# Attention with feed-forward on one core: key halves copied from GpSimd's DMA queue, high and low parts of shared buffers kept together, x and the weights split and moved one slot ahead

## The chip, the cores and the metric

The kernel runs on one core of a Trainium2 chip. The metric is the device time of one execution in microseconds (us), lower is better. The engines are TensorE (PE in the rows; its weight loads are PEld), VectorE (DVE), ScalarE (ACT), GpSimd (POOL) and SyncE (SP, which only issues DMAs here). Each runs its own list of instructions in order and waits on semaphores.

## What is computed

The input x is 8 batches of 1024 tokens with 256 features. It passes a self-attention block with 16 heads of width 64, then a gated feed-forward block; each has a layer normalisation in front and behind and a residual.

```python
q = einsum('bsd,hpd->bhsp', LN(x), q_w) + q_b      # k and v alike
attn = softmax(einsum('bhqp,bhkp->bhqk', q, k) / sqrt(64), axis=2)   # over the queries
ctx = einsum('bhqk,bhkp->bqhp', attn, v)
x = x + LN(ctx.reshape(B, S, 1024) @ l_w.T + l_b)
xr, xk = mixes of LN(x) and LN(x) of the token before, by mu_r, mu_k
x = x + LN(sigmoid(xr @ W_r) * (relu(xk @ W_k)**2 @ W_v))
```

Softmax runs over the queries (axis 2), so each key has a sum of its own, and the reciprocal of that sum can be multiplied into the key's row of v.

## The kernel before

**Numbers as pairs.** Most products keep 32-bit precision by splitting each operand into a high and a low part (`*_hi`, `*_lo`) and adding three products. ScalarE or VectorE makes the high part by a copy to fp32r, and GpSimd or VectorE makes the low part by a subtraction. Two products with 64 rows each run side by side in the two halves of the TensorE array. So an operand is often wanted in the other 64 partitions too, and a DMA copies it there: `move_w` for the weights, `move_xn` for the normalised x, `move_k` for the keys.

**Slots.** The unit of work is a slot: one pair of heads of one batch, 64 slots in all (slots 0 to 7 are batch 0, and so on). For each of 8 key tiles `kt` and each of the 2 heads, TensorE computes scores (`score0`, `score1`), VectorE takes the negated maximum (`neg_max`), ScalarE the exponential with its sum (`e_ring`, `e_sum`), VectorE the reciprocal (`e_inv`), GpSimd the scaled v (`v_scaled` out of `v_pair`), and TensorE adds the key tile's part to `context`. All engines run scores two tiles ahead of the context products. In slot i TensorE runs four groups: scores of tile 2g+2, context of tiles 2g and 2g+1, scores of tile 2g+3, and then a piece of side work. In the last group the scores are those of tiles 0 and 1 of slot i+1.

**Side work.** `first_side`, `second_side` and `third_side` compute queries and keys of slot i+1 (four units, numbered 0 to 3 in `QK`) and the value projection of one 128-token tile of the next batch (`own_v(1)`, then `own_v(0)`), two 12-product units at a time. `fourth_side` does the rest: feed-forward products of an earlier tile, a transpose of x, the output projection, and `feed_v`. Not all slots have all of this: batch 0 (slots 0 to 7) has no output projection and no feed-forward (`depth` 0), slots 8 to 11 start these one by one, and the slots of the last batch (56 to 63) have no value projection (`pre` is false), so that their output projection stands in `third_side`. After slot 63 eight short stages finish the last eight tiles (`last_slot`).

**The way of v.** The value projection of a tile goes from PSUM through `v_out` (VectorE, `in_v`) to DRAM (`store_v`), one DMA for each of `own_v(1)` and `own_v(0)`. At the end of slot i SyncE waits until both have landed and then starts `load_v(i + 1)`, which brings the v of the next slot into `v_pair`:

```python
if s.more:
    if s.pre:
        sp.wait_ge(v_out_dma, s.i * 32 + 48)
    load_v(s.i + 1, 1 - s.par)
```

GpSimd's first `v_scaled` of slot i+1 waits for it, and so do TensorE's first context products of slot i+1.

**The way of x and the weights.** VectorE splits the transposed tile of x in slot i (`in_split`), SyncE moves it (`move_xn`), and the second and third side work of slot i use it. The projections of the next batch's first slot need the last of these moves, and they stand in `first_side` of the last slot of each batch (slots 7, 15, 23 and so on, `p == 7`). `split_w(i + 2)` is the last thing that GpSimd does in slot i, behind two `v_scaled`, and `move_w(i + 2)` opens SyncE's part of slot i+1. SyncE's order in a slot is `move_w`, `load_x`, `load_context`, `load_w`, `move_xn`, `move_k` of unit 0, `load_residual`, two `store_v`, `move_k` of unit 3, `load_v`.

Of the kernel before, what the change touches and what calls it, by code (L numbers as in the profile page):

```python
# [11 lines left out]
P = 128  # L12
# [4 lines left out]
def attention_ffn_block(nc, x, wqk, bqk, wv, vb, wl, lb, ffn, mu, out, v_scr, c_scr):  # L17
# [23 lines left out]
    W_Q = (slice(0, P), slice(Dh, Dh + P))  # L41
# [8 lines left out]
    with ExitStack() as ctx:  # L50
# [11 lines left out]
        xt_hi, xt_lo = (sb(f"xt_{m}", [P, 2, DC, 2, HALF], F32R) for m in ("hi", "lo"))  # L62

        q_hi, q_lo = sb("q_hi", [P, 2, 2, HALF], F32R), sb("q_lo", [P, 2, 2, HALF], F32R)
        k_parts = "hi lo x_hi x_lo".split()
        k_first = {m: sb(f"k_{m}_first", [P, HALF], F32R) for m in k_parts}
        k_last = {m: sb(f"k_{m}_last", [P, HALF], F32R) for m in k_parts}
# [9 lines left out]
        w_hi, w_lo = sb("w_hi", [P, DC, 2, W_COLS], F32R), sb("w_lo", [P, DC, 2, W_COLS], F32R)  # L77
        x_n = sb("x_n", [P, D])
        xn_hi, xn_lo = sb("xn_hi", [P, DC, 2, P], F32R), sb("xn_lo", [P, DC, 2, P], F32R)
# [29 lines left out]
        def sems(names):  # L109
# [48 lines left out]
            "sp": ((xt_dma, 64), (v_out_dma, 16), (c_out_dma, 16), (out_dma, 16)),  # L158
# [37 lines left out]
        V_ORDER = (1, 0)  # L196

# [15 lines left out]
        class Slot:  # L213


            def __init__(self, i, b, p, par, odd, last=False, high_rows=False, depth=4, pre=True, xt=True, w=True,
                         qk=True, more=True):
                self.i, self.b, self.p, self.par, self.r = i, b, p, par, int(high_rows)
                self.xt_now, self.xt_later = odd ^ last, 1 - odd
                self.b_next = b + 1 if last else b  # L220
                self.opening = depth == 0 and not last
                self.pre, self.xt, self.w, self.qk, self.more = pre, xt, w, qk, more
                self.out, self.post, self.ffn, self.fin = (depth >= d for d in (1, 2, 3, 4))

        def walk(fori, first_tiles, slot, last_slot):

            def batch(b, odd, depth=4, xt_last=True):
                with fori(0, 2) as q:
                    for par in range(2):
                        slot(Slot(b * 8 + q * 2 + par, b, q * 2 + par, par, odd, depth=depth))  # L230
                for p in range(4, KT):
                    slot(Slot(b * 8 + p, b, p, p % 2, odd, last=p == 7, high_rows=True, depth=depth,
                              xt=p < 7 or xt_last))
# [3 lines left out]
            for p in range(KT):  # L237
                slot(Slot(8 + p, 1, p, p % 2, 1, last=p == 7, high_rows=p >= 4, depth=min(p + 1, 4)))
# [34 lines left out]
        def k_tile(part, par, c):  # L273
            return (k_last if c else k_first)[part][:, :]

        def q_tile(part, par, c):
            return (q_hi if part == "hi" else q_lo)[:, par, c, :]
# [5 lines left out]
        def first_split(t):  # L283

            return (q_hi[:, :, :, :], q_lo[:, :, :, :]) if t < 4 else (xt_hi[:, 1], xt_lo[:, 1])
# [21 lines left out]
        def context_parts(odd):  # L307

            if odd:
                return [t[:, B % 2, 0, :, :].rearrange("p s (g c) -> p (s g) c", c=P) for t in (xt_hi, xt_lo)]  # L310
# [6 lines left out]
        def _(sp):  # L317
# [21 lines left out]
            def load_w(n, pair):  # L339
                sp.wait_ge(w_lo_done, n + 1)  # L340
                sp.sem_inc(sp_passed, 1)
                sp.dma_start(w_raw[:, :, 0:P], wqk[pair][:, :, 0:P]).then_inc(w_raw_dma, 16)
                sp.dma_start(w_raw[:, :, P:P + Dh], wqk[pair][:, :, 0:Dh]).then_inc(w_raw_dma, 16)
                sp.dma_start(w_raw[:, :, W_K], wqk[pair][:, :, P:2 * P]).then_inc(w_raw_dma, 16)
# [11 lines left out]
            def move_w(n):  # L356
                sp.wait_ge(w_lo_done, n + 2)
                sp.sem_inc(sp_passed, 1)
                for part in (w_hi, w_lo):
                    swap_rows(part[:, :, 1, :], part[:, :, 0, :], w_other_dma)  # L360

            def move_xn(j, r, buf, t):
                sp.wait_ge(xn_step, xn_at(j, "low"))
                sp.sem_inc(sp_passed, 1)
                for dst, src in ((xt_hi, xn_hi), (xt_lo, xn_lo)):
                    for other in range(2):
# [977 lines left out]
```

## Time and profile before

| | |
|---|---|
| time, median of 3 runs | 2970.85 us (2967.43 to 2975.26) |
| the profiled execution | 2971.09 us, its span 2969.0 us |
| busy share of the span | PE 92%, DVE 73%, ACT 58%, POOL 36% |
| mean granted TensorE clock | 0.959 of full speed |

The span runs from the first to the last instruction of the one profiled execution, and 2.1 us of its time lie around it. A busy share says how much of the span an engine was at work. The granted clock is the share of TensorE's full clock (2.4 GHz) that the chip allowed; 0.5 is 1.2 GHz.

### The profile page before, as it was taken

The numbers are of one execution on the slowest core, as the hardware profiler recorded it, in microseconds if no ns is written. First come the engines' busy times: TensorE is split into PE (matmuls) and PEld (weight loads), VectorE is DVE, ScalarE is ACT, GpSimd is POOL, SyncE is SP. The second block draws the span as 40 slices with busy tenths as digits, with TensorE's granted clock in tenths as the row PEclk, the third lists the DMA queues.
The fourth block names the chain that finished last, engine by engine and source line by source line (L and its number), as shares of the span: only waits on it lengthen the run. The fifth ranks groups of instructions, "written<-read, shape, count | busy, mean of one in ns | idle before, by whom it ended". The sixth has DMA issues, their size and how long they took to land.

```text
span 2969.0 us, 59765 instructions
## 1 busy us (share of the span) xinstructions
PE 2718.6 (92%) x18176; PEld 1704.7 (57%) x18176; DVE 2161.0 (73%) x3444; ACT 1728.6 (58%) x3030; POOL 1079.7 (36%) x1534
## 2 busy tenths in 40 slices
PE   5999989999999999999999999999999999999644
PEld 4554455665666556665656566666566655555444
DVE  3555556787778868886788778778788877777555
ACT  2666656665666656665666656666566666666211
POOL 1222223343334433443444334334333443333232
PEclk9999999999999999999999999999999999999766
DMA  8344334443444444444444434444444443333110
GB/s 216 92 111 107 99 97 128 126 120 102 133 122 114 114 124 116 124 116 120 113 118 127 127 105 116 129 126 113 108 133 123 116 109 106 97 96 87 47 43 20
DMA packets 378705, 329.56 MB, mean 111 GB/s; under 512 B 47712, under 2 KB 326368, under 8 KB 378336
## 3 DMA queue, kind: packets, MB, share of 16 engines
q1 hardware_dynamic: 302688, 284.69, 35.8%
q10 hardware_dynamic: 75776, 41.95, 5.2%
q8 instruction: 115, 1.88, 0.3%
q14 instruction: 126, 1.03, 0.1%
HBM read 108.41 MB, written 75.50 MB: 62 GB/s over the span
## 4 chain that ended last, share of the span: by engine, by line
PE 65%; DMA 10%; DVE 7%; SPq 7%; issue 6%; POOL 4%; ACT 1%; POOLq 0%; DVEq 0%; ACTq 0%
PE context L1147 23%; PE score L1137 18%; PE side L1114 16%; DMA v_pair<-v_scr 6%; PE side L1083 5%; PE context L1083 3%; DVE neg_max L844 2%; DMA w_lo<-w_lo 2%; SPq L354 2%; SPq L383 2%; POOL k_lo_last L483 2%; POOL w_lo L483 1%; SPq L382 1%; DVE mix L887 1%; DMA v_scr<-v_out 1%
## 5 line engine op out<-in xcount | busy, mean ns | idle before, releaser
L654 ACT ACTIVATE e_ring<-score,neg_max 128x1024 f32<-128x1024 f32 x1024 | 1137.7, 1113 | 874.9 <-DVE neg_max L844 862.6
L844 DVE TENSOR_REDUCE neg_max<-score 128x1 f32<-128x1024 f32 x1024 | 1216.3, 1215 | 453.8 <-PE score L1137 447.6
L1147 PE MATMUL context<-e_ring,v_scaled 128*64 128x512 f32 x4096 | 953.7, 608 | 18.2 <-POOL v_scaled L515 18.2
L1147 PEld LDWEIGHTS context<-e_ring,v_scaled 128*64 128x64 f32 x4096 | 275.6, 138 | 565.4 <-issue 473.1
L515 POOL TENSOR_TENSOR v_scaled<-v_pair,e_inv 128x128 f32<-128x128 f32 x512 | 201.6, 399 | 874.7 <-DVE e_inv L848 674.4
L1114 PE MATMUL side<-xt_hi,w_hi 64*128 64x512 f32 x1024 | 301.2, 411 | 63.9 <-DMA w_lo<-w_lo 24.1
L1114 PE MATMUL side<-xt_lo,w_hi 64*128 64x512 f32 x1024 | 293.9, 399 | 0.0
L1114 PE MATMUL side<-xt_hi,w_lo 64*128 64x512 f32 x1024 | 293.6, 398 | 0.0
L641 ACT ACTIVATE qk_f<-side,qk_bias 128x512 f32<-128x512 f32 x256 | 175.3, 685 | 136.7 <-PE side L1114 116.7
L1137 PE MATMUL score<-q_hi,k_hi_first 64*128 64x512 f32 x512 | 227.8, 445 | 16.9 <-ACT e_ring L654 15.1
L1137 PE MATMUL score<-q_hi,k_x_hi_first 64*128 64x512 f32 x512 | 228.3, 446 | 1.2 <-ACT e_ring L654 0.7
L1137 PE MATMUL score<-q_hi,k_hi_last 64*128 64x512 f32 x512 | 214.2, 418 | 3.8 <-ACT e_ring L654 3.8
L1137 PE MATMUL score<-q_hi,k_x_hi_last 64*128 64x512 f32 x512 | 214.2, 418 | 0.2 <-ACT e_ring L654 0.2
L1137 PE MATMUL score<-q_hi,k_lo_first 64*128 64x512 f32 x512 | 202.4, 395 | 0.0
L1137 PE MATMUL score<-q_lo,k_hi_first 64*128 64x512 f32 x512 | 202.3, 395 | 0.0
L1137 PE MATMUL score<-q_lo,k_x_hi_first 64*128 64x512 f32 x512 | 202.3, 395 | 0.0
L1137 PE MATMUL score<-q_hi,k_x_lo_first 64*128 64x512 f32 x512 | 202.1, 395 | 0.0
L1137 PE MATMUL score<-q_lo,k_hi_last 64*128 64x512 f32 x512 | 200.0, 391 | 0.0
L1114 PEld LDWEIGHTS side<-xt_hi,w_hi 64*128 64x128 f32 x1024 | 142.0, 191 | 100.9 <-issue 75.2
L1137 PE MATMUL score<-q_lo,k_x_hi_last 64*128 64x512 f32 x512 | 199.9, 390 | 0.0
L489 POOL TENSOR_TENSOR var_eps<-mean_var,eps 128x1 f32<-128x1 f32 x248 | 47.1, 190 | 419.8 <-DVE mean_var L810 419.4
L1137 PE MATMUL score<-q_hi,k_x_lo_last 64*128 64x512 f32 x512 | 199.1, 389 | 0.0
(177 smaller groups left out, 6607.1 us busy)
## 6 DMA issues: line engine op xcount, KB each, us to landing
v_pair<-v_scr SPq DMA_DIRECT2D x64, 512.0 KB, 5.1
c_scr<-c_out ACTq DMA_DIRECT2D x64, 512.0 KB, 4.6
c_lo<-c_scr SPq DMA_DIRECT2D x60, 512.0 KB, 3.8
v_scr<-v_out SPq DMA_DIRECT2D x112, 256.0 KB, 2.3
w_hi<-w_hi SPq DMA_DIRECT2D x128, 160.0 KB, 2.6
w_lo<-w_lo SPq DMA_DIRECT2D x128, 160.0 KB, 2.7
w_raw<-in_wqk SPq DMA_DIRECT2D x128, 128.0 KB, 3.3
k_x_hi_first<-k_hi_first SPq DMA_DIRECT2D x128, 128.0 KB, 2.4
```

What stands on the lines that cost most here:

```text
L354: sp.dma_start(dst[head_rows(r)].bitcast(F32), src[head_rows(1 - r)].bitcast(F32)).then_inc(done, 16)
L383: sp.dma_start(dst[0:Dh, :].bitcast(F32), src[Dh:P, :].bitcast(F32)).then_inc(k_dma[c], 16)
L483: return pool.tensor_tensor(out, full, high.bitcast(F32), ALU.subtract)
L489: pool.tensor_tensor(var_eps[:, row:row + 1], mean_var[:, row, 1:2], eps[:, :], ALU.add).then_inc(done, 1)
L515: pool.tensor_tensor(v_scaled[:, kt % E_KEYS, :].rearrange("p (h c) -> p h c", h=2), v_pair[:, par, kt, :].rearrange("p (h c) -> p h c", h=2),
L641: act.activation(qk_f[:, :], AT_QK[u], ACT.Identity, bias=qk_bias[:, BIAS_ROW[u], bass.ds(pair, 1)], scale=Dh ** -0.5 if QK[u][0] == "q" e ...
L654: act.activation(e_ring[:, (2 * kt + h) % (2 * E_KEYS), :], score[h][:, :], ACT.Exp, bias=neg_max[:, kt % 2, h:h + 1], accum_out=e_sum[:, ...
L844: dve.reduce_max(neg_max[:, kt % 2, h:h + 1], score[h][:, :], AX.X, negate=True).then_inc(max_done, 1)
L1083: mm = pe.matmul(out, a, b, start=first and k == 0, stop=last and k == len(terms) - 1)
L1114: mm = pe.matmul(bank, a, b, start=k == 0, stop=k == 6 * DC - 1)
L1137: mm = pe.matmul(score[h][:, halves(c)], k[rows, keys], q_tile(qp, par, c)[rows, :], start=term == 0, stop=term == 2)
L1147: mm = pe.matmul(context[head_rows(h), halves(c)], v_scaled[:, kt % E_KEYS, head_rows(h)], e_ring[:, (2 * kt + h) % (2 * E_KEYS), halves(c ...
```

## The change

High and low parts move into one buffer each (`xt`, `q`, `xn`, `w`, `k_own0`, `k_own1`), so that one DMA carries both: `move_w` and the halves of `move_xn` issue 2 and 4 DMAs in place of 4 and 8, `load_w` 2 in place of 3. `move_k` issues 2 in place of 4, and it stands in GpSimd's list, right behind the subtraction that makes the low part. `in_split`, `move_xn`, `split_w` and `move_w` stand one slot earlier, at its end. TensorE's transpose of x stands at the head of `fourth_side`, and `feed_v` waits for `in_split`. In batch 0 (now named `thin`) half of the third side work stands in `fourth_side`. In the last batch 3 of the 8 groups of the output projection stand in `fourth_side`. The rolled loop of two slots in each batch is written out.

```diff
             def move_w(n):
...
-                for part in (w_hi, w_lo):
-                    swap_rows(part[:, :, 1, :], part[:, :, 0, :], w_other_dma)
+                swap_rows(w[:, :, :, 1, :], w[:, :, :, 0, :], w_other_dma)
             def move_xn(j, r, buf, t):
...
+                for other in range(2):
+                    sp.dma_start(xt[head_rows(r), buf, :, :, other, bass.ts(t, P)].bitcast(F32),
+                                 xn[head_rows(r ^ other), :, :, 0, :].bitcast(F32)).then_inc(xt_dma, 16)
+                swap_rows(xn[:, :, :, 1, :], xn[:, :, :, 0, :], xn_other_dma)
+            def move_k(n, c):                                     (in GpSimd's block)
+                pool.wait_ge(lo_done, lo_at(n, QK.index(("k", c))))
+                for r in range(2):
+                    pool.dma_start(k_moved[c][head_rows(r)].bitcast(F32),
+                                   k_own[c][head_rows(1 - r)].bitcast(F32)).then_inc(k_dma[c], 16)
             def slot(s):                                          (SyncE)
-                if s.qk:
-                    move_w(s.i + 1)
...
-                if s.pre:
-                    move_xn(s.i, s.r, s.xt_later, s.p % 4)
-                if s.qk:
-                    move_k(s.i + 1, 1 - s.par, 0)
...
-                if s.qk:
-                    move_k(s.i + 1, 1 - s.par, 1)
                 if s.more:
                     if s.pre:
                         sp.wait_ge(v_out_dma, s.i * 32 + 48)
                         sp.sem_inc(sp_passed, 1)
                     load_v(s.i + 1, 1 - s.par)
+                if s.w:
+                    move_w(s.i + 2)
+                if s.xt:
+                    move_xn(s.i + 1, (s.p + 1) % PAIRS // 4, s.xt_filled, (s.p + 1) % 4)
             def slot(s):                                          (GpSimd)
                 if s.qk:
                     split_qk(s.i + 1, other, 0)
+                    move_k(s.i + 1, 0)
                 if s.out:
                     split_context(s.i - 8)
                 scale_v(s.i, s.par, 4)
...
                 if s.qk:
                     split_qk(s.i + 1, other, 3)
+                    move_k(s.i + 1, 1)
+                if s.w:
+                    split_w(s.i + 2)
                 if s.ffn:
                     split_ka(s.i - 10)
                 if s.more:
                     scale_v(s.i + 1, other, 0)
                     scale_v(s.i + 1, other, 1)
-                if s.w:
-                    split_w(s.i + 2)
             def slot(s):                                          (ScalarE)
-                split_next(s, 3)
+                if not s.thin:
+                    split_next(s, 3)
                 exps_ahead(s, 8)
+                if s.w and not s.thin:
+                    high_w(s.i + 2)
                 keep_context(s.i)
                 store_context(s.i, s.b, s.p)
+                if s.thin:
+                    split_next(s, 3)
+                    high_w(s.i + 2)
             def slot(s):                                          (VectorE)
-                if s.pre:
-                    in_split(s.i, s.fin)
...
-                if s.pre:
+                if s.pre and not s.thin:
                     in_v(s.i, V_ORDER[1])
...
                 max_ahead(s, 9, 0)
                 max_ahead(s, 9, 1)
+                if s.thin:
+                    in_v(s.i, V_ORDER[1])
+                if s.xt:
+                    in_split(s.i + 1)
             def third_side(s):                                    (TensorE)
-                    project_pair(own_v(0), unit_qk(3, s.xt_now))
+                    project_pair(own_v(0), unit_qk(3, s.xt_now), FIRST_STEPS if s.thin else range(6 * DC))
...
-                    project_out(s.i - 8, AT_OUT)
+                    project_out(s.i - 8, AT_OUT, groups=OUT_EARLY)
             def fourth_side(s):
+                if s.thin:
+                    project_pair(own_v(0), unit_qk(3, s.xt_now), LAST_STEPS)
+                if s.xt:
+                    pe.wait_ge(f_done, f_at(s.i + 1, 3))
+                    transpose_xn(s.i + 1)
...
+                elif s.out:
+                    project_out(s.i - 8, AT_OUT, groups=OUT_LATE)
-                if s.qk:
+                if s.xt:
+                    pe.wait_ge(xn_step, xn_at(s.i + 1, "low"))
+                elif s.qk:
                     pe.wait_ge(f_done, f_at(s.i + 1, 3))
...
-                if s.xt:
-                    transpose_xn(s.i + 1)
```

The next rows are VectorE's at the end of slot 5, in batch 0, before the change. `side0` holds the second half of the value projection, `side1` the transposed x.

```order
L839 TENSOR_TENSOR v_out<-side0,v_bias 128x512
L844 TENSOR_REDUCE neg_max<-score0 128x1
L848 RECIPROCAL e_inv<-e_sum 128x2
L844 TENSOR_REDUCE neg_max<-score1 128x1
L813 TENSOR_SCALAR x_n<-x_n,mean_var,rstd 128x256
L848 RECIPROCAL e_inv<-e_sum 128x2
L844 TENSOR_REDUCE neg_max<-score0 128x1
L844 TENSOR_REDUCE neg_max<-score1 128x1
L848 RECIPROCAL e_inv<-e_sum 128x2
```

The same place in the changed kernel:

```order
L840 TENSOR_REDUCE neg_max<-score0 128x1
L844 RECIPROCAL e_inv<-e_sum 128x2
L840 TENSOR_REDUCE neg_max<-score1 128x1
L811 TENSOR_SCALAR x_n<-x_n,mean_var,rstd 128x256
L844 RECIPROCAL e_inv<-e_sum 128x2
L840 TENSOR_REDUCE neg_max<-score0 128x1
L840 TENSOR_REDUCE neg_max<-score1 128x1
L835 TENSOR_TENSOR v_out<-side0,v_bias 128x512
L796 CAST xn<-side1 128x2x128
L799 TENSOR_TENSOR xn<-side1,xn 128x2x128
L844 RECIPROCAL e_inv<-e_sum 128x2
```

The second `v_out` moved from ahead of the maxima of tile 0 of the next slot to behind those of its tile 1, and the split of x follows it there.

GpSimd's rows in a full slot (one with feed-forward and value projection) before the change, from its fourth `v_scaled` on:

```order
L515 TENSOR_TENSOR v_scaled<-v_pair,e_inv 128x128
L483 TENSOR_TENSOR k_lo_first<-qk_f,k_hi_first 128x512
L483 TENSOR_TENSOR c_lo<-c_lo,c_hi 128x1024
L515 TENSOR_TENSOR v_scaled<-v_pair,e_inv 128x128
L483 TENSOR_TENSOR q_lo<-qk_f,q_hi 128x512
```

And in the changed kernel:

```order
L503 TENSOR_TENSOR v_scaled<-v_pair,e_inv 128x128
L464 TENSOR_TENSOR k_own0<-qk_f,k_own0 128x512
L494 DMA k_moved0<-k_own0 64x1024 x2
L464 TENSOR_TENSOR c_lo<-c_lo,c_hi 128x1024
L503 TENSOR_TENSOR v_scaled<-v_pair,e_inv 128x128
L464 TENSOR_TENSOR q<-qk_f,q 128x512
```

Two DMA issues now stand between the low part of the keys and the next `v_scaled`.

## Rows read from the trace of the kernel before

**Rows 1.** The page: each engine's busy us, share of the span, instructions.

```profile
PE 2718.6 (92%) x18176; PEld 1704.7 (57%) x18176; DVE 2161.0 (73%) x3444; ACT 1728.6 (58%) x3030; POOL 1079.7 (36%) x1534
```

**Rows 2.** Single slots, PE alone: length, busy, granted clock, DMA share, GB/s.

```profile
1379.40:1429.10 49.70, 43.78 (x286) 0.93 0.38 103
1556.50:1597.50 41.00, 41.00 (x286) 1.00 0.45 123
```

**Rows 3.** TensorE's waits from 571 to 2491 us: total, times, longest.

```profile
PE side L1114 <- DMA xt_lo<-xn_lo: 22.7, 4, 5.9
PE side L1114 <- DMA w_lo<-w_lo: 13.2, 13, 1.6
PE side L1114 <- issue: 11.8, 5, 6.6
```

**Rows 4.** Stretches: length, busy us of PE (PEld, DVE, ACT, POOL), clock, DMA share.

```profile
112.70:447.90 335.20, 303.64 (x1874) 167.15 (x1874) 186.98 (x249) 203.52 (x336) 84.94 (x121) 0.92 0.40 104
447.90:571.70 123.80, 117.77 (x804) 71.56 (x806) 90.31 (x140) 78.69 (x134) 46.42 (x65) 1.00 0.46 122
571.70:2491.40 1919.70, 1867.87 (x12780) 1177.66 (x12780) 1515.83 (x2420) 1198.63 (x2115) 760.58 (x1076) 0.99 0.44 119
2491.40:2739.70 248.30, 232.97 (x1550) 140.20 (x1550) 182.88 (x282) 159.87 (x282) 97.00 (x132) 1.00 0.34 93
```

**Rows 5.** TensorE's waits from 2491 to 2781 us.

```profile
PE side L1083 <- POOL ka_lo L483: 10.2, 7, 1.5
```

**Rows 6.** TensorE where slot 2 passes into slot 3 (time, length, [idle before]); stretch behind it.

```profile
196.34 0.44 PE L1089 MATMUL side<-ident,x_n 128*128 128x128 f32 x2
198.36 0.50 PE L1137 MATMUL score<-q_hi,k_hi_first 64*128 64x512 f32 x1 [1.58 <-ACT e_ring L654]
202.20 1.12 PE L1147 MATMUL context<-e_ring,v_scaled 128*64 128x512 f32 x2 [1.21 <-POOL v_scaled L515]
...
202.20:237.28 35.08, 35.08 (x220) 0.94 0.34 85
```

**Rows 7.** VectorE, SyncE, GpSimd at the same place; DMA times, 100 to 420 us.

```profile
190.01 0.69 DVE L839 TENSOR_TENSOR v_out<-side,v_bias 128x512 f32<-128x512 f32 x1 [0.49 <-PE side L1114]
195.77 2.36 DVE L844 TENSOR_REDUCE neg_max<-score 128x1 f32<-128x1024 f32 x2 [1.30 <-PE score L1137]
...
190.96 0.40 SPq L349 DMA_DIRECT2D v_scr<-v_out  x1
196.73 0.37 SPq L375 DMA_DIRECT2D v_pair<-v_scr  x1
...
201.75 0.76 POOL L515 TENSOR_TENSOR v_scaled<-v_pair,e_inv 128x128 f32<-128x128 f32 x2 [8.03 <-DMA v_pair<-v_scr]
...
DMA to landing us min/median/max: 2.3/2.3/2.9
...
DMA to landing us min/median/max: 4.8/5.2/5.4
```

**Rows 8.** The chain that ended last, slots 32 and 33: TensorE's pieces of side work.

```profile
1476.62 2.88 PE side L1083 x24
...
1496.74 2.75 PE side L1114 x24
```

**Rows 9.** SyncE's DMA issues: one of a key move, and the longest.

```profile
1494.67 0.60 SPq L383 DMA_DIRECT2D k_x_hi_first<-k_hi_first  x1
...
37.31 2.87 SPq L412 DMA_DIRECT2D v_scr<-e_ring  x1
```

**Rows 10.** GpSimd in full slot 33, and the context product that waits for it.

```profile
1492.75 1.27 POOL L483 TENSOR_TENSOR k_lo_first<-qk_f,k_hi_first 128x512 fp32r<-128x512 f32 x1
1495.74 2.42 POOL L483 TENSOR_TENSOR c_lo<-c_lo,c_hi 128x1024 fp32r<-128x1024 f32 x1 [1.71 <-DVE c_hi L798]
1498.12 0.40 POOL L515 TENSOR_TENSOR v_scaled<-v_pair,e_inv 128x128 f32<-128x128 f32 x1
...
1500.77 0.65 PE L1147 MATMUL context<-e_ring,v_scaled 128*64 128x512 f32 x2
```

More of the change, by code:

```diff
@@ L60, in attention_ffn_block @@
         ffn_hi, ffn_lo = sb("ffn_hi", [P, 3, DC, D], F32R), sb("ffn_lo", [P, 3, DC, D], F32R)
[L62 to L67, printed above, removed]
+        HI, LO = 0, 1
+        xt = sb("xt", [P, 2, 2, DC, 2, HALF], F32R)
+        q = sb("q", [P, 2, 2, 2, HALF], F32R)
+        k_own = [sb(f"k_own{c}", [P, 2, HALF], F32R) for c in range(2)]
+        k_moved = [sb(f"k_moved{c}", [P, 2, HALF], F32R) for c in range(2)]
         e_ring = sb("e_ring", [P, 2 * E_KEYS, S])
@@ L227, in batch @@
             def batch(b, odd, depth=4, xt_last=True):
[L228 to L233, printed above, removed]
+                for p in range(PAIRS):
+                    slot(Slot(b * 8 + p, b, p, p % 2, odd, depth=depth, xt=p < 7 or xt_last))
             first_tiles()
             batch(0, 0, depth=0)
-            for p in range(KT):
-                slot(Slot(8 + p, 1, p, p % 2, 1, last=p == 7, high_rows=p >= 4, depth=min(p + 1, 4)))
+            for p in range(PAIRS):
+                slot(Slot(8 + p, 1, p, p % 2, 1, depth=min(p + 1, 4)))
             with fori(1, B // 2 - 1) as pair_of_batches:
@@ L547, in first_tiles @@
                 power_in(0)
-                for u in range(4):
-                    split_qk(0, 0, u)
+                split_qk(0, 0, 0)
+                move_k(0, 0)
+                split_qk(0, 0, 1)
+                split_qk(0, 0, 2)
+                split_qk(0, 0, 3)
+                move_k(0, 1)
                 for kt in range(2):
@@ L1106, in unit_v, with project_pair @@
                     t for k in range(DC) for other in range(2)
[L1107 removed]
+                    for t in split_terms(x[rows, HI, k, other, :], x[rows, LO, k, other, :],
                                          wv_hi[rows, k, other, :], wv_lo[rows, k, other, :])]
[L1110 to L1111 removed]
+            def project_pair(on_low_rows, on_high_rows, steps=range(6 * DC)):
+                for k in steps:
                     for bank, done, terms in (on_low_rows, on_high_rows):
@@ L1150, in weighted, with project_out @@
                 mm.then_inc(context_done, 1)
-            def project_out(n, bank, odd=0):
+            def project_out(n, bank, odd=0, groups=range(PAIRS)):
                 c_hi, c_lo = context_parts(odd)
                 pe.wait_ge(c_lo_done, n + 2)
-                split_product(bank, [(c_hi[:, g, :], c_lo[:, g, :], wl_hi[:, g, :], wl_lo[:, g, :])
-                                     for g in range(PAIRS)]).then_inc(att_done, 1)
+                mm = split_product(bank, [(c_hi[:, g, :], c_lo[:, g, :], wl_hi[:, g, :], wl_lo[:, g, :])
+                                          for g in groups], first=0 in groups, last=PAIRS - 1 in groups)
+                if PAIRS - 1 in groups:
+                    mm.then_inc(att_done, 1)
             def transpose_y(n, bank):
@@ L1204, in first_tiles @@
                         pe.wait_ge(first_out, 2 * t - 2)
-                    tile = [part[:, :, :, bass.ts(t % 4, P)] for part in first_split(t)]
-                    project_pair(*(unit_v(c, first_bank(t, c), first_v, *tile) for c in range(2)))
+                    tile = first_split(t)[:, :, :, :, bass.ts(t % 4, P)]
+                    project_pair(*(unit_v(c, first_bank(t, c), first_v, tile) for c in range(2)))
                 pe.wait_ge(f_done, f_at(0, 3))
```

126 lines of the change are left out of this document (55 added, 71 removed).

## The prediction

> **What bounds the kernel now.** I read the page first. TensorE is busy 2718.6 us [rows 1] of a span of 2969.0, so most of the time is its work, and a change that removes no product can only win from the 250 us in which it is idle, and from stretches in which its clock is low. The next view is therefore TensorE's busy time cut by slots; I cut where ScalarE copies `context` out, once in each slot, some 1.5 us before the last scores of the slot's fourth group end.
>
> Slot 35 takes 41.00 us, and TensorE is busy in all of it at granted clock 1.00 [rows 2]. Such a full slot has nothing to win. The view shows four places that have.
>
> - *Batch ends.* Slot 31 takes 49.70 us at clock 0.93 [rows 2]. TensorE's waits in this part are mostly five or six long ones at the side work, of up to 5.9 us for the move of x and 6.6 us (a wait whose end the profile names "issue", at the same product) [rows 3].
> - *Weights.* Thirteen waits of up to 1.6 us, 13.2 us in all, for the moved `w_lo` [rows 3].
> - *The last batch.* From 2491.40 to 2739.70 TensorE is idle for 248.30 - 232.97 = 15.3 us [rows 4], 10.2 us of it (in seven slots) before `feed_v`, for GpSimd's `ka_lo` [rows 5].
> - *Batch 0.* Slots 1 to 8 take 335.20 us with TensorE busy for 303.64, at clock 0.92 [rows 4]. The work is less than a full slot's, yet each takes about 41 us (one, the last, more). At the end of slot 2 TensorE first waits 1.58 us for the exponential and then 1.21 us for `v_scaled` [rows 6], and GpSimd waited for the load of `v_pair` [rows 7].
>
> **The change part by part.** The sum is made against the profiled execution's 2971.1 us, which stands 0.2 us above the median.
>
> *1. Full slots, 571.7 to 2491.4 us.* These are 45 slots in 1919.7 us, TensorE busy 1867.9 [rows 4]. With x moved a slot ahead, the last move of a batch starts about a group, 41.0 / 4 = 10 us, before the side work that needs it. The split itself fits: VectorE's two maxima end 1.8 us after the last scores (term 3), and the two small instructions of the split stand behind them, while TensorE has, among other work, the 2.88 us of the output projection [rows 8] ahead of `feed_v`, which now waits for the split. `move_w` is a slot ahead too. So all three waits of [rows 3] go (47.7 us), and with them the low clock behind each batch end: slot 31 loses 8.7 us, of which its waits are 5.9. At 41.0 us each 45 slots take 1845. I leave 5 us for what stays (the jump back of the outer loop, now and then a late `v_scaled`): 1850, **-70 us**. Bounds: 1845, and, if only the batch ends are won (six times 8 us), 1872.
>
> *2. The key copies.* SyncE loses four issues, each about 0.60 us [rows 9], in each of two places, one of them right ahead of `load_v`; that only helps a load that in full slots has time. GpSimd gets two issues in each place, for which the trace has no row. Nearest are SyncE's, 0.60 us, and at worst 2.87 us [rows 9]. The tight place is the middle of a full slot: the low part of the keys ends at 1494.02, then `c_lo` (2.42) and `v_scaled` (0.40) must be done before TensorE takes it at 1500.77 [rows 10]. That leaves 6.75 - 2.82 = 3.9 us for two issues, 1.96 us each. With the 0.60 us row, or with twice it, the copies cost nothing; at 2.87 they cost 1.8 us a slot. I take nothing, since these are plain copies like SyncE's, and put the rest into a rival.
>
> The Trainium skill ("SBUF — State Buffer", section "SBUF: two separate sides") speaks against this part: descriptors of a DMA issued from GpSimd are written by its own cores, and they are locked out while VectorE runs an operation in a two-port mode; its section "A bandwidth-pool intuition that's wrong" tells of a DMA that goes from about 620 to 3100 ns so. No row of this kernel shows such an issue. By 3.1 us for each, an estimate from that page, two issues would overrun the room by 2.3 us in each of some 50 slots, and the kernel would end near 3015 us.
>
> *3. Batch 0, where the change costs.* Half of `own_v(0)` now runs behind the last scores of the slot, and `in_v` for it stands behind both maxima of tile 1. But `load_v` of the next slot still waits for this store. Let T be the end of those scores (196.34 in slot 2 [rows 6]). The maxima end at 198.13 = T+1.8 [rows 7], `v_out` takes 0.65 more: T+2.45. From there the chain goes as before: store issued 0.26 later (190.70 to 190.96), 2.3 to land, 0.25 to the next issue, 5.2 to land, 0.6 to TensorE's first context product [rows 6, 7]. That is T+11.0. Before, `v_out` ended at 190.70, T-5.6, and TensorE's first context product started at 202.20, T+5.9 [rows 6, 7]. From there to the next T it took 35.08 us at clock 0.94 [rows 6]; without the half pair of units that now stands behind T (half of 2.75 us [rows 8], so 1.4) 33.7. So a slot becomes 11.0 + 33.7 = 44.7 us. Slots 1 to 8 took 335.2 [rows 4]. Afterwards slots 1 to 7 take 44.7 each, slot 7 too, since it loses a wait for x such as slot 31's; slot 8 has its full third side work: 11.0 + 35.1 = 46.1. Sum 359.0, **+24 us**. Slot 0 ends its count 1.4 us earlier, **-1.4**. If the low clock lasted longer behind the longer wait, it would be 46 us a slot, +33.
>
> *4. Slots 9 to 11.* 123.8 us with 117.8 busy at clock 1.00 [rows 4]; here `v_out` is early again and `load_v` no longer stands behind a key move. **-6**.
>
> *5. Last batch.* Three of eight groups of the output projection, 3/8 of 2.88 or 1.1 us [rows 8], now run before `feed_v`, so the waits of 1.5 us shrink to some 0.4, and `w` is early: of 15.3 us idle 2.4 stay, and 1 us comes from slot 63. **-14**.
>
> *6. The start.* Fewer and larger moves ahead of the first value projection, **-2**. The last stages, from 2781 us on, are as before.
>
> Sum: -70 + 0 + 24 - 1.4 - 6 - 14 - 2 = -69, so 2971.1 - 69 = **2902 us**.
>
> **The rivals.**
>
> *A. GpSimd's issues are dear (slower).* Place: the middle of each full slot, ahead of `v_scaled` for tile 4. Each us above 1.96 per issue costs 2 us in each of some 52 slots, and 69 us are given back at about 2.6 us per issue. At 2.87 us the loss is 1.8 x 52 = 95 us: 2997. For it: two issues stand in a row in front of TensorE's supplier, and nothing bounds them in this trace. Against it: the 0.60 us rows, and that GpSimd is idle for 64% of the span. The page named above would make it so.
>
> *B. Batch 0 does not get slower.* If `load_v` had been late for another reason, or TensorE kept the 5.9 us from T to its first context product, slots 1 to 7 would take 5.9 + 33.7 = 39.6 and slot 8 41.0, 318 in all, -17 in place of +24: 2861. Against it speaks that 8.03 us of GpSimd's idle time ended with just this load [rows 7].
>
> *C. The batch ends stay.* If moves issued together at the slot's end (v, weights, x, keys) delay each other so that x still comes late, 7 x 8 us are not won: 2958. Against it: 10 us of room, where loads and stores land in 2.3 and 5.2 us [rows 7].
>
> **How the numbers follow.** Forecast 0.62, A 0.15, B 0.13, C 0.10. Measurement tells about 0.3% (9 us) from no change. The forecast, B and C are all faster; of A 0.12 ends slower, 0.02 within 0.3%, 0.01 faster. So faster 0.86, within 0.02, slower 0.12. The range runs from somewhat below B, with term 1 at its bound, to between C and an A with mild costs: 2850 to 2955. The forecast's own range is 2885 to 2920.
>
> **What would show it.** In the changed profile: slots 15, 23, 31 and so on at about 41 us at clock 1.00, and no wait for the move of x; slots 1 to 7 at 44 to 46 us, with TensorE waiting some 4 us for `v_scaled` and GpSimd for `v_pair`; the last batch's slots at about 39.3 us; GpSimd's issues under 2 us each and no wait for `v_scaled` of tile 4. A wait there in every full slot would make the prediction wrong; so would slots 1 to 7 below 41 us.

## The result: 1% faster, less than half of what was forecast

| | before | after |
|---|---|---|
| median of 4 runs, us | 2969.72 (2967.43 to 2975.26) | 2941.01 (2938.38 to 2943.13) |
| profiled execution, span, us | 2969.0 | 2938.9 |

The ratio is 0.99, 95% interval 0.9883 to 0.9917. So 29 us are won of 69 forecast; the sign is right and the time lies in the range, but outside the forecast's own 2885 to 2920.

**The profile after.** First the page: the engines' busy lines, GpSimd's DMA issues (busy us, mean ns of one), one group of VectorE's instructions, and how many us the key moves take to land.

```profile
span 2938.9 us, 57352 instructions
PE 2716.5 (92%) x18176; PEld 1703.5 (58%) x18176; DVE 2193.0 (75%) x3444; ACT 1727.4 (59%) x3030; POOL 1243.1 (42%) x1790
...
L494 POOL DMA_DIRECT2D k_moved<-k_own x256 | 164.5, 644 | 81.8 <-POOL k_own L464 74.5
...
L883 DVE SCALAR_TENSOR_TENSOR mix<-mix,mu_sb,y_t 128x128 f32<-128x128 f32 x256 | 162.2, 692 | 0.4
...
k_moved<-k_own POOLq DMA_DIRECT2D x256, 256.0 KB, 4.3
```

Beside [rows 1] TensorE's work is the same, as it must be, and GpSimd is busy for 163.4 us more, which is the 256 DMA issues of `move_k` (164.5 us, 644 ns each). So the price that term 2 had no row for is that of a SyncE issue. But VectorE is busy for 32 us more too, though no instruction was added to it. Its `mix` group, which the change doesn't touch, takes 692 ns for one. Before it took 557:

```profile
L887 DVE SCALAR_TENSOR_TENSOR mix<-mix,mu_sb,y_t 128x128 f32<-128x128 f32 x256 | 127.3, 557 | 0.4
```

Where the time went shows in TensorE's stretches, cut at ScalarE's copy of `context` as in [rows 4], and in single slots (length, busy, granted clock, DMA share).

```profile
115.10:471.00 355.90, 304.70 (x1886) 167.98 (x1887) 184.50 (x250) 205.58 (x339) 104.96 (x155) 0.92 0.41 99
...
588.40:2470.60 1882.20, 1860.75 (x12771) 1173.74 (x12771) 1546.95 (x2420) 1197.02 (x2115) 878.12 (x1257) 1.00 0.45 122
2470.60:2709.70 239.10, 234.67 (x1550) 139.40 (x1550) 186.35 (x282) 159.18 (x281) 112.00 (x155) 1.00 0.35 96
...
1088.60:1130.20 41.60, 41.34 (x286) 1.00 0.44 123
1380.30:1424.30 44.00, 41.23 (x286) 1.00 0.43 118
1424.30:1471.40 47.10, 43.03 (x286) 0.96 0.41 111
```

| stretch | before | after | difference | forecast |
|---|---|---|---|---|
| start and slot 0 | 112.7 | 115.1 | +2.4 | -3.4 |
| slots 1 to 8 | 335.2 | 355.9 | +20.7 | +24 |
| slots 9 to 11 | 123.8 | 117.4 | -6.4 | -6 |
| slots 12 to 56 | 1919.7 | 1882.2 | -37.5 | -70 |
| slots 57 to 63 | 289.6 | 279.5 | -10.1 | -14 |
| behind it | 188.0 | 188.8 | +0.8 | 0 |
| sum | 2969.0 | 2938.9 | -30.1 | -69.4 |

32 of the 39 us that are missing lie in the full slots. The batch ends are mended: slot 31, 49.70 us at clock 0.93 in [rows 2], is 44.0 at 1.00, and the five other batch ends from slot 15 to slot 55 take 41.1 to 41.6 us. But an ordinary full slot, 24 here, takes 41.6 us and not the 41.0 of slot 35 in [rows 2]. The waits of TensorE from 588 to 2470 us say who is late:

```profile
PE context L1146 <- POOL v_scaled L503: 17.2, 51, 2.0
PE score L1136 <- issue: 3.6, 1, 3.6
```

All waits for moved x and weights of [rows 3] are gone. In their place stand 51 short waits for `v_scaled`, about one in each slot: 43 of them at tile 5, one (in slot 31) at tile 4. Rival A named the middle of the slot too, but tile 4 and another mechanism, an issue of over 1.96 us.

**Inside slot 24.** GpSimd first, then VectorE, on the timeline of after (time, length, instruction).

```profile
1110.27 1.56 POOL L494 DMA_DIRECT2D k_moved<-k_own  x2 [0.59 <-POOL k_own L464]
1111.84 2.41 POOL L464 TENSOR_TENSOR c_lo<-c_lo,c_hi 128x1024 fp32r<-128x1024 f32 x1
...
1114.55 1.29 POOL L464 TENSOR_TENSOR q<-qk_f,q 128x512 fp32r<-128x512 f32 x1
1118.17 0.40 POOL L503 TENSOR_TENSOR v_scaled<-v_pair,e_inv 128x128 f32<-128x128 f32 x1 [2.33 <-DVE e_inv L844]
...
1109.86 0.43 DVE L916 TENSOR_TENSOR ff<-ff,x 128x256 f32<-128x256 f32 x1
1110.21 0.41 DVE L811 TENSOR_SCALAR att<-att,mean_var,rstd 128x256 f32<-128x256 f32 x1
1110.53 0.69 DVE L796 CAST c_hi<-c_lo 128x1024 fp32r<-128x1024 f32 x1
1111.74 2.36 DVE L840 TENSOR_REDUCE neg_max<-score 128x1 f32<-128x1024 f32 x2
1114.01 2.77 DVE L883 SCALAR_TENSOR_TENSOR mix<-mix,mu_sb,y_t 128x128 f32<-128x128 f32 x4
```

Behind `k_own` GpSimd waits 0.59 us for its own subtraction and then issues for 1.56 us: 1.05 for the first, beside which VectorE does `att` and the cast to `c_hi`, and 0.51 for the second. `c_hi` is ready at 1111.22, and `c_lo` starts at 1111.84, 0.6 us behind it; where nothing is in its way (experiment 2) it starts 0.2 behind. `v_scaled` of tile 4 still comes in time: here the estimate of term 2, 2.15 us into a room of 3.9, held. What is late is something that term 2 didn't look at. `c_lo`, `v_scaled` and `q` run back to back on GpSimd until 1115.84, and the four `mix` instructions of VectorE, recorded as started at 1114.01, take 2.77 us; the chain below shows the first ending at 1115.91, just behind `q`. Then a maximum, `e_inv` and `v_scaled` of tile 5 follow one on the other, and TensorE starts on tile 5 at 1118.62, 0.26 late. The chain that ended last, at the same place:

```profile
1114.10 1.81 DVE mix L883
...
1115.92 0.68 DVE mix L883 x3
...
1118.62 1.94 PE context L1146 x8
```

Slot 31 shows the same, enlarged. There GpSimd stood for 3.65 us before the issue (a wait whose end the profile names "issue"; it is the 129th DMA that GpSimd issues, and the wait comes again at the 255th, at the end of slot 62), and `c_lo` started 3.2 us behind `c_hi`. TensorE waits 2.01 us for `v_scaled` of tile 5 there, and 0.76 for that of tile 4:

```profile
1404.81 1.11 POOL L494 DMA_DIRECT2D k_moved<-k_own  x2 [3.65 <-issue]
1405.94 2.40 POOL L464 TENSOR_TENSOR c_lo<-c_lo,c_hi 128x1024 fp32r<-128x1024 f32 x1
1408.65 1.27 POOL L464 TENSOR_TENSOR q<-qk_f,q 128x512 fp32r<-128x512 f32 x1
...
1405.50 5.36 DVE L883 SCALAR_TENSOR_TENSOR mix<-mix,mu_sb,y_t 128x128 f32<-128x128 f32 x4
```

Again VectorE's first `mix` is over (its three others take 0.8 us of the 5.36) when GpSimd's `q` is, at 1409.92.

This is **theory P**: the issues in front of `c_lo` push GpSimd's string of three instructions later, that string holds VectorE's `mix`, and VectorE feeds `v_scaled` of tile 5, which had no room. The first rival, **Q**, is that the larger DMAs or the changed order of SyncE stretch the full slots; the second, **R**, that more of GpSimd's work anywhere in the slot costs this much.

**Batch 0.** VectorE, SyncE, GpSimd and TensorE where slot 2 passes into slot 3:

```profile
203.47 2.35 DVE L840 TENSOR_REDUCE neg_max<-score 128x1 f32<-128x1024 f32 x2 [1.67 <-PE score L1136]
...
206.51 0.40 SPq L347 DMA_DIRECT2D v_scr<-v_out  x1
208.97 0.35 SPq L370 DMA_DIRECT2D v_pair<-v_scr  x1
...
213.62 1.11 POOL L503 TENSOR_TENSOR v_scaled<-v_pair,e_inv 128x128 f32<-128x128 f32 x3 [1.89 <-DMA v_pair<-v_scr]
...
214.17 5.05 PE L1146 MATMUL context<-e_ring,v_scaled 128*64 128x512 f32 x16 [2.87 <-POOL v_scaled L503]
```

These answer to [rows 6, 7]. The maxima end at 205.82, so T is 1.8 us earlier, 204.0, and the first context product starts at T+10.2; the chain was to give T+11.0. The load of `v_pair` lands in 4.5 us (median of slots 1 to 8) and not in 5.2. TensorE's waits from 115 to 471 us are of three kinds, which come once or twice in each slot:

```profile
PE context L1146 <- POOL v_scaled L503: 22.6, 8, 3.2
PE score L1136 <- ACT e_ring L648: 20.5, 15, 2.0
PE side L1088 <- ACT qk_f L635: 7.3, 8, 0.9
```

**The start.** TensorE at the first projection from `xt`:

```profile
43.30 4.42 PE L1113 MATMUL side<-xt,w 64*128 64x512 f32 x24 [5.33 <-issue]
```

### The profile page after: what moved, and what is told of

Its sections match the earlier page's. It is cut to its first block, busy times and chain, and to the rows that moved or that the text cites. A ratio compares the mean times of both kernels' runs of the same rounds, so it can differ in the third digit from the quotient of the medians.

```text
span 2938.9 us, 57352 instructions
## 1 busy us (share of the span) xinstructions
PE 2716.5 (92%) x18176; PEld 1703.5 (58%) x18176; DVE 2193.0 (75%) x3444; ACT 1727.4 (59%) x3030; POOL 1243.1 (42%) x1790
## 4 chain that ended last, share of the span: by engine, by line
PE 72%; DVE 14%; issue 6%; DMA 3%; POOL 2%; ACT 1%; SPq 0%; DVEq 0%; POOLq 0%; ACTq 0%
PE context L1146 27%; PE score L1136 20%; PE side L1113 11%; PE side L1082 7%; DVE neg_max L840 6%; DVE mix L883 5%; PE context L1082 4%; DMA v_scr<-v_out 2%; DMA v_pair<-v_scr 1%; POOL v_scaled L503 1%; PE score L1082 1%; PE side L1088 1%; DVE gate L901 1%; DVE mix_hi L796 0%; DVE stats L805 0%
## 5 line engine op out<-in xcount | busy, mean ns | idle before, releaser
L1136 PE MATMUL score<-q,k_own 64*128 64x512 f32 x3072 | 845.6, 406 | 31.7 <-ACT e_ring L648 28.0
L1136 PE MATMUL score<-q,k_moved 64*128 64x512 f32 x3072 | 846.0, 407 | 2.1
L1136 PEld LDWEIGHTS score<-q,k_own 64*128 64x128 f32 x3072 | 540.0, 186 | 285.4 <-ACT e_ring L648 198.8
L1136 PEld LDWEIGHTS score<-q,k_moved 64*128 64x128 f32 x3072 | 540.2, 186 | 80.1 <-ACT e_ring L648 24.1
L1113 PE MATMUL side<-xt,w 64*128 64x512 f32 x3072 | 541.2, 390 | 6.6 <-issue 5.3
L1113 PEld LDWEIGHTS side<-xt,w 64*128 64x128 f32 x3072 | 415.2, 185 | 54.1 <-issue 5.7
L1113 PE MATMUL side<-wv_hi,xn 64*128 64x512 f32 x896 | 298.5, 391 | 0.0
L494 POOL DMA_DIRECT2D k_moved<-k_own x256 | 164.5, 644 | 81.8 <-POOL k_own L464 74.5
L648 ACT ACTIVATION_READ_ACCUMULATOR e_ring<-score,neg_max 128x1 f32 x1024 | 198.7, 194 | 0.0
L1113 PEld LDWEIGHTS side<-wv_hi,xn 64*128 64x128 f32 x896 | 164.8, 184 | 25.2 <-issue 12.2
L1113 PE MATMUL side<-wv_lo,xn 64*128 64x512 f32 x448 | 173.4, 387 | 0.0
```

The costliest lines, as they stand in the source:

```text
L494: pool.dma_start(k_moved[c][head_rows(r)].bitcast(F32), k_own[c][head_rows(1 - r)].bitcast(F32)).then_inc(k_dma[c], 16)
L648: act.activation(e_ring[:, (2 * kt + h) % (2 * E_KEYS), :], score[h][:, :], ACT.Exp, bias=neg_max[:, kt % 2, h:h + 1], accum_out=e_sum[:, ...
L1113: mm = pe.matmul(bank, a, b, start=k == 0, stop=k == 6 * DC - 1)
L1136: mm = pe.matmul(score[h][:, halves(c)], k[rows, kp, keys], q_tile(qp, par, c)[rows, :], start=term == 0, stop=term == 2)
```

## The experiments

The changes to the kernel are shown as edits of after, or of before where it is said. Ratios are to the kernel before, run on the same chip, each with its 95% interval.

### 1. The key moves back on SyncE, all else as changed

```diff
 GpSimd:
     split_qk(s.i + 1, other, 0)
-    move_k(s.i + 1, 0)
...
     split_qk(s.i + 1, other, 3)
-    move_k(s.i + 1, 1)
 SyncE:
     load_w(s.i + 2, (s.p + 2) % PAIRS)
+    move_k(s.i + 1, 0)
...
     store_v(s.i, s.b + 1, s.p, c)
+    move_k(s.i + 1, 1)
```

> The changed kernel with one part undone: both key moves are issued by SyncE again (two DMAs each, the first behind the load of the weights, the second between the store of v and the load of the next v); all else as changed. Theory P (place in GpSimd's list): the two issues and the wait ahead of them push GpSimd's low part of the context by about 0.7 us; VectorE's first mixing instruction, which reads two operands from SBUF, ends only when GpSimd's string of work ends; so the maximum of tile 6, the reciprocal of tile 5 and its v_scaled come 0.5 us late, and TensorE waits. Without the issues the four mixing instructions take 2.2 us in place of 2.8, the context products of tiles 4 and 5 take 3.6 us in place of 4.1, full slots 41.0 to 41.1 us in place of 41.5; about 45 slots, 20 to 25 us off: 2916 to 2921. Rival Q (more work at the slot's end, larger DMAs, or the split of x behind the maxima is what slows full slots): full slots stay at 41.5, within 5 us of 2941. Batch 0 slots stay at 44 us by both, or grow by up to 1.3 us each through the issues ahead of the load of v.

Measured: 2932.2 us, ratio 0.9882 (0.9865 to 0.9899). Its slots 1 to 8, slots 12 to 56, and its wait for `v_scaled` in slots 1 to 8:

```profile
115.60:499.50 383.90, 310.28 (x1886) 170.04 (x1888) 184.34 (x250) 205.29 (x340) 86.48 (x122) 0.90 0.37 92
...
616.00:2468.20 1852.20, 1846.70 (x12771) 1180.19 (x12773) 1516.76 (x2420) 1197.41 (x2116) 761.92 (x1077) 1.00 0.46 123
...
PE context L1148 <- POOL v_scaled L511: 45.1, 8, 6.3
```

Slots 12 to 56 together are 30 us shorter than in after, and `mix` is back at 557 ns. Q is out: the large DMAs and, but for the key moves, SyncE's order are all still there. But batch 0 grew by 28 us, where the expectation had about 10. The key moves now stand ahead of `load_v`, whose chain ends last there. Where slot 2 passes into slot 3 the load is issued 3.3 us behind the store in place of 2.5, and in slots 1 to 8 it lands in 6.4 us in place of 4.5:

```profile
DMA to landing us min/median/max: 6.1/6.4/6.8
```

So moving the copies off SyncE, which the prediction took for worth nothing, saves 28 us as this kernel is ordered, and putting them ahead of `c_lo` on GpSimd spends 30.

### 2. The first key move one step later on GpSimd

```diff
     split_qk(s.i + 1, other, 0)
-    move_k(s.i + 1, 0)
     if s.out:
         split_context(s.i - 8)
     scale_v(s.i, s.par, 4)
     split_qk(s.i + 1, other, 1)
+    move_k(s.i + 1, 0)
```

> The changed kernel with only the first key move put later in GpSimd's list: behind the low part of the query that follows v_scaled of tile 4, where GpSimd idles 2.3 us, instead of behind the low part of the keys. GpSimd still issues the same four DMAs. Theory P (place): as if SyncE issued them: mixing 2.2 us, context products of tiles 4 and 5 take 3.6 us, full slots 41.0 to 41.1 us, about 2916 to 2921. Rival Q (other parts of the change): no difference, 2941. Rival R (a DMA issued by GpSimd slows VectorE or the transfers wherever it stands): no difference or less than half of the gain.

Measured: 2905.31 us, ratio 0.9792 (0.9777 to 0.9807). Slots 12 to 56; GpSimd and VectorE at the place of the fence above:

```profile
589.50:2439.10 1849.60, 1844.88 (x12771) 1.00 0.46 124
...
1104.83 2.41 POOL L464 TENSOR_TENSOR c_lo<-c_lo,c_hi 128x1024 fp32r<-128x1024 f32 x1 [1.72 <-DVE c_hi L796]
...
1108.89 1.11 POOL L494 DMA_DIRECT2D k_moved<-k_own  x2
...
1107.45 2.17 DVE L883 SCALAR_TENSOR_TENSOR mix<-mix,mu_sb,y_t 128x128 f32<-128x128 f32 x4
```

The same issues on the same engine, a few us later: slots 12 to 56 together 32.6 us shorter, `mix` 2.17 us as before the change, `c_lo` waiting for `c_hi` again. That decides against R and for P. Slots 1 to 8 stay as in after (357.3). The kernel is at 2905 us, the forecast was 2902: with this one line moved, term 1 comes out at 1849.6 where it said 1850.

### 3. `load_v` ahead of the stores in batch 0

SyncE issues the load of the next slot's `v_pair` first and waits for the stores only in the last slot of a batch. The new last argument of `load_v` makes it wait for one `v_scaled` more.

```diff
+    early = s.more and s.pre and s.p != 7
+    if early:
+        load_v(s.i + 1, 1 - s.par, 1)
     if s.pre:
         for c in V_ORDER:
             store_v(s.i, s.b + 1, s.p, c)
-    if s.more:
+    if s.more and not early:
```

> The changed kernel, but the load of the next v stands ahead of the two stores of v and does not wait for them, except in the last slot of a batch, where the stored v is needed. Theory V (the load behind the late second store of v sets batch 0's slots): the wait of 2.9 us for v_scaled in slots 1 to 7 goes; what remains are waits of 0.9 us for the last projection and 2.0 us for the exponential, so these slots take 41 to 41.5 us in place of 44.3, and slot 8 keeps its wait: 7 x 3 = about 20 us off, 2920. Slots 16 to 55 do not change. Rival (ScalarE's late copy of the last projection and of the weights sets these slots, and v_scaled is just behind it): below 5 us off.

Measured: 2928.56 us, ratio 0.9866 (0.9847 to 0.9884). Slots 1 to 8 take 345.2 us at clock 0.92, and the wait for `v_scaled` in them falls to a third:

```profile
PE context L1149 <- POOL v_scaled L506: 7.2, 8, 2.3
```

So the store and the load behind it do cost time, 10.7 us, but not all that batch 0 lost, and not the 20 expected. The waits for the exponential and for `qk_f` stay, and so does the clock of 0.92.

### 4. Batch 0 ordered like the others

```diff
-    self.thin = depth == 0
+    self.thin = False
```

> The changed kernel with the treatment of batch 0 undone: the whole third side work stands in its place, the second half of v leaves VectorE ahead of the maxima of the next slot's first tiles, and ScalarE does the last projection ahead of them too. Everything else as changed. Theory V: the load of v starts 8 us earlier and no wait for v_scaled is left; TensorE waits only about 1.6 us for the exponential; slots 1 to 7 take 36.5 to 38 us in place of 44.3, and slot 8 38 to 40: 45 to 60 us off, 2881 to 2896. Rival (batch 0's slots are set by something that this arrangement hides, a slot's total of exponentials and maxima): they return to 41 us as before the change, 25 us off, 2916.

Measured: 2884.96 us, ratio 0.9724 (0.9709 to 0.9739). Slots 1 to 8, and the only wait of TensorE in them:

```profile
114.80:416.40 301.60, 284.13 (x1874) 162.51 (x1876) 187.66 (x249) 204.02 (x338) 103.33 (x154) 0.98 0.44 116
...
PE score L1136 <- DVE xn L799: 17.5, 8, 2.2
```

The slots shrink by 54 us to 37.7 each, 34 us below before the change. So the treatment of batch 0 (half of the third side work, with its copies, behind the last scores), a part of the change, costs 54 us with all else as changed: TensorE is busy for 20.6 us less at the higher clock, and 33.7 us of idle time go. The expectation had the exponential as the wait that stays; it is VectorE's split of x, 2.2 us in each slot.

### 5. Before, with GpSimd's string pushed later by idle work

```diff
     if s.out:
+        for m in range(2):
+            pool.tensor_tensor(idle[:, m, :], v_bias[:, 0:HALF], v_bias[:, HALF:HP], ALU.subtract)
         split_context(s.i - 8)
```

> The kernel before, with nothing of the change in it, but with two subtractions of 128 x 512 from constants into a spare buffer put into GpSimd's list, between the low part of the first keys and the low part of the context (wherever a slot has an output projection). Their result is not used. They take about 2 x 1.27 = 2.5 us; GpSimd idles for 1.7 there, so the low part of the context comes 0.8 us later, as much as in the changed kernel or a little more. Theory P (lateness in GpSimd's list, through VectorE's first mixing instruction): the four mixing instructions take 2.9 to 3.0 us in place of 2.2, the context products of tiles 4 and 5 take 4.1 to 4.3 us in place of 3.6, and full slots without another wait go from 41.0 to 41.6 us; about 25 us in all, 2992. Rival (DMAs from GpSimd's queue, or the work moved to the slot's end, make the difference): nothing but the delay of the low part, within 5 us of 2967.

Measured: 3070.25 us, ratio 1.0331 (1.0308 to 1.0353): 99 us slower, where P as stated gave 25. `mix` is hardly longer, 588 ns for one. The idle subtractions and VectorE beside them:

```profile
1622.15 2.75 POOL L580 TENSOR_TENSOR idle<-v_bias 128x512 bf16<-128x512 f32 x2
1625.84 2.40 POOL L484 TENSOR_TENSOR c_lo<-c_lo,c_hi 128x1024 fp32r<-128x1024 f32 x1 [0.93 <-DVE c_hi L801]
...
1622.37 1.38 DVE L923 TENSOR_TENSOR ff<-ff,x 128x256 f32<-128x256 f32 x1
1623.67 1.38 DVE L816 TENSOR_SCALAR att<-att,mean_var,rstd 128x256 f32<-128x256 f32 x1
...
1625.99 2.33 DVE L847 TENSOR_REDUCE neg_max<-score 128x1 f32<-128x1024 f32 x2
```

Two instructions of VectorE, 0.43 and 0.41 us in after, take 1.38 each, for as long as an idle subtraction does, and everything behind them, two maxima first, is 1.9 us later; TensorE then waits up to 0.96 us for the exponential. The experiment didn't push `c_lo` past `c_hi`, as it was meant to, since `c_hi` moved with it. It shows the hold itself, on two other instructions, at a larger price: GpSimd's added 2.75 us cost TensorE about 2.0 us of each full slot (43.6 against 41.6, medians of slots 12 to 56).

### 6. Before, with only the key moves on GpSimd

Four issues in each place, ahead of `c_lo` and behind unit 3, as the buffers of before ask for it.

```diff
 SyncE:
-    move_k(s.i + 1, 1 - s.par, 0)
...
-    move_k(s.i + 1, 1 - s.par, 1)
 GpSimd:
     split_qk(s.i + 1, other, 0)
+    move_k(s.i + 1, other, 0)
...
     split_qk(s.i + 1, other, 3)
+    move_k(s.i + 1, other, 1)
```

> The kernel before with one part of the change alone and doubled: the key moves are issued by GpSimd behind the low parts of the keys, four DMAs each, since high and low parts are in separate buffers (the changed kernel has two). Theory P: a wait of 0.6 us and four issues of 0.5 to 0.6 us (up to 1 us for one) end at 1494.0 + 3.2 = 1497.2 by the clock of slot 33, where the low part of the context began at 1495.7: 1.5 us late. The mixing instructions take 3.6 to 3.9 us, context products of tiles 4 and 5 take 4.8 to 5.1 us, full slots 42.2 to 42.5; some 48 slots lose 1.3 us, 60 us, from which come off some 8 us for batch 0, whose load of v no longer stands behind a key move: 3010 to 3025. Rival (a DMA issue by GpSimd costs nothing beyond the first 0.5 us): within 25 us of 2967.

Measured: 2997.55 us, ratio 1.0094 (1.0074 to 1.0114). `mix`, the longest kind of issue, and TensorE's waits for `v_scaled`:

```profile
L883 DVE SCALAR_TENSOR_TENSOR mix<-mix,mu_sb,y_t 128x128 f32<-128x128 f32 x256 | 212.5, 889 | 0.4
...
L498 POOL DMA_DIRECT2D k_x_hi_first<-k_hi_first x64 | 60.7, 948 | 43.9 <-POOL k_lo_first L467 36.7 <-issue 7.2
...
PE context L1143 <- POOL v_scaled L507: 72.3, 59, 1.7
```

Twice the issues, and `mix` rises by 332 ns and not 135: 44 us lost in slots 12 to 56 (1964.0), 22 won in slots 1 to 8 (313.4). The expectation had 3010 to 3025 us, with a loss of 60 and a gain of 8. This edit alone makes the kernel slower, by the mechanism of P and not by that of rival A: no single issue is over 1.06 us.

### 7. Experiments 2 and 4 together, the outer loop written out

```diff
-    with fori(1, B // 2 - 1) as pair_of_batches:
+    for pair_of_batches in range(1, B // 2 - 1):
```

> The changed kernel with three edits: the first key move later in GpSimd's list, batch 0 treated as the other batches are, and the loop over pairs of batches written out as well. By theories P and V the two first gains add up, since they are in different slots: 32 and 54 us as their stretches show (slots 12 to 56 at 1850, slots 1 to 8 at 301 us). Written out, slot 32 has no jump back, so its wait of 2.9 us and the low clock behind it go: 5 us more. 2941 - 32 - 54 - 5 = 2850. Rival (the gains overlap, or more instructions to fetch cost something in each slot): 2860 or more.

Measured: **2838.74 us**, ratio 0.9557 (0.9541 to 0.9573), the fastest kernel here. Slots 12 to 56:

```profile
532.90:2372.50 1839.60, 1838.75 (x12772) 1.00 0.46 124
```

TensorE is idle for 0.9 us of 1839.6. The gains add up: experiment 2 took 36 us off after, experiment 4 56, and the loop another 10: slots 12 to 56 take 1839.6 us, where experiment 2 has 1849.6. Of these 4.7 are slot 32, where the loop jumps back (45.5 us in experiment 2, 40.8 here). The rest is spread over the slots, 40.98 to 40.83 us each (medians), and no run here says why.

### 8. After, with the first moves of x in halves again

High and low part of the first moves are separate DMAs, as before the change.

```diff
-    swap_rows(split[:, :, :, 1, :], split[:, :, :, 0, :], first_other_dma[g])
+    for m in (HI, LO):
+        swap_rows(split[:, m, :, 1, :], split[:, m, :, 0, :], first_other_dma[g])
```

> The changed kernel with the moves of x ahead of slot 0 in halves again: 16 DMAs of half the size, high and low parts apart, in the order of the kernel before. Theory S (the larger moves land later): TensorE's wait of 5.3 us ahead of the first projections shrinks by 2 us, to the level before, while its first wait grows from 10.0 to 12.5 us; the first slot's copy of the context comes at 114 to 115 us as before or 2 us earlier than 115.1. Rival (something else in the start is later, such as the split of x that now stands in it): the wait stays at 5 us.

Measured: 2944.4 us (two runs), ratio 0.9913 (0.9887 to 0.9938), not to be told from after. In the trace TensorE waits 2.65 us at the first product from `xt` in place of 5.33, and 12.80 at the first value product in place of 10.01; slot 0 ends at 112.8, not 115.1. So the larger DMAs win at one wait and lose as much at the next. The 2.3 us by which slot 0 ends earlier are lost again in slot 1, which takes 46.2 us and not 43.2.

## Why the prediction was right and wrong

*Term 1, full slots, -70: right, once term 2's loss is out of it.* The waits of [rows 3] are gone, and experiment 2 has 1849.6 us for a forecast of 1850. The 5 us left for what stays were mostly one thing, the jump back in slot 32: 45.5 us in experiment 2, 4.5 above the other slots. TensorE's wait there was 1.8 us before, 3.6 in after and 2.9 in experiment 2.

*Term 2, the key copies, 0: wrong, and this is the step that failed.* It measures +32.6 us in slots 12 to 56 (1882.2 against 1849.6). Slots 31 and 32 are 4.8 of these, with GpSimd's stand of 3.65 us, which the term didn't have; the other slots are 0.6 us longer each (41.58 against 40.98, medians). Half of the 32.6 us is idle time of TensorE (21.5 against 4.7 us). The other half stands in its busy time, 1860.75 us against 1844.88: among others, 16 context products that ran in one piece of 3.65 us now run in two pieces of 1.94, with the wait between them. The price of an issue was well chosen, 0.64 us beside 0.60. What failed is the account of the room: I took the deadline of `v_scaled` of tile 4, [rows 10], for the only one (it was missed once, in slot 31), and asked whether an issue is longer than 1.96 us. GpSimd's lateness also reaches TensorE by a second way, through VectorE, whose `mix` instructions stand until GpSimd's string ends, and that way had 0.2 us of room (in experiment 2 `v_scaled` of tile 5 is ready at 1111.41, and TensorE, which starts on the 16 products of tiles 4 and 5 at 1109.84, is half way through them at about 1111.6). I had asked who waits for GpSimd by a semaphore, not whom it holds without one.

The Trainium skill ("SBUF — State Buffer", section "SBUF: two separate sides") has the rule that covers it, in the section that the prediction had cited: VectorE and GpSimd share one pair of ports as an exclusive lock, and a VectorE instruction with two SBUF inputs takes part in it against a GpSimd instruction that reads SBUF, whoever comes first keeping it for a whole instruction. The traces agree on who is held: `mix` and `ff`, which read two operands in SBUF (0.43 to 1.38 us for `ff`), and not the maxima, which read PSUM (2.33 to 2.36 us for two, with and without the hold). They differ in how long: in slot 24 `mix` stood beside the end of `c_lo`, `v_scaled` and `q`, more than one instruction. The prediction drew only on what the page says of a DMA issue, up to 3.1 us; the longest key issue of GpSimd took 1.06.

*The sentence that SyncE's lost issues help only a load that has time* was also wrong for batch 0: experiments 1 and 6 put what they are worth at 28 and 22 us for slots 1 to 8.

*Term 3, batch 0, +24: right in size (+20.7) and in the chain of the changed slot, wrong about the slot before.* T+10.2 was measured for T+11.0, since `v_pair` lands sooner, and 34.1 us from there for 33.7. But the term says that the chain goes "as before" with the load 2.55 us behind the store's issue. By [rows 7] it was 5.8 us (190.96 to 196.73), because the key move stood between; the last of its four issues:

```profile
195.62 0.60 SPq L383 DMA_DIRECT2D k_x_lo_last<-k_lo_last  x1
```

So a gain was there to be had, and the new order of batch 0 hid it: without that order the stretch is 34 us below before (experiment 4), and the order costs 54, not 24. Nor was the chain all that held the new slots: experiment 3 takes most of it away and wins only 10.7. Rival B is out.

*Term 4, slots 9 to 11, -6:* -6.4. *Term 5, last batch, -14:* -10.1. Slots 57 to 62 are 39.9 us each, 39.4 in experiment 2, where 39.3 was named: most of what is missing is term 2 again. The waits for `ka_lo` shrank to 0.4 us, as forecast.

*Term 6, the start, -2 (and -1.4 for slot 0): wrong by 6 us*, with +2.4. The wait at the first value product fell, 12.5 to 10.0, but TensorE waits 5.33 us at the next place, the first product from `xt`, which the term didn't follow; before it waited 0.59 there. Experiment 8 puts 2.7 us of that down to the merged move of x. The rest stays open.

*Rival C* is out: no wait for moved x is left. *Rival A* had the right sign and the middle of the slot, and the wrong tile, mechanism and price.

## What to carry to other kernels

Work put on GpSimd, DMA issues too, is costed twice: against what waits for GpSimd by semaphore, and against the VectorE instructions that it holds beside it (here those with two SBUF operands, and one `TENSOR_SCALAR` with one), with what these feed. Ask of each place how much room the second way has; one line further down the same work may cost nothing. And where a transfer is last in its chain, a move ahead of it in the same queue costs time, in its issues and in the later landing, even if the same move is free in every other stage.

## What the runs showed of the hardware

- A VectorE instruction beside GpSimd's back-to-back work can stand for more than one GpSimd instruction: in slot 31 the first `mix` took some 4.6 us beside `c_lo`, `v_scaled` and `q`; before the change the longest of the four took 1.4.
- It isn't only instructions with two tensor operands: the TENSOR_SCALAR on `att` took 1.38 us beside an idle subtraction and 0.41 without.
- Key moves of 256 KB landed in 3.7 us (medians) whether SyncE issued them (experiment 1) or GpSimd one step later (experiment 2), and in 4.3 us in after; SyncE's of 128 KB before the change in 2.3 to 2.9. By these runs it is the size more than the queue.
- Merged DMAs land later than their halves did: `w` 5.9 us for 2.6 and 2.7, `xt` 4.8 for 2.0 and 2.4. They also moved in SyncE's order, close behind the load of `v_pair`, and no run parts the two causes. A slot of lead hides it in full slots.
- GpSimd stands for 3.6 us ahead of single DMA issues, at regular counts: its 129th and 255th in after, its 129th, 253rd, 377th and 501st in experiment 6, which has twice the issues. In experiments 2 and 7, where the first key move stands later, the wait at the 129th is 0.15 us at most; the one at the 255th stays. No run says what it waits for.
- The load of `v_pair` (512 KB) in slots 1 to 8 landed in 4.5 us in after and in 6.4 with two key moves issued right ahead of it from the same queue (experiment 1).
